# x turned in blocks by VectorE and put in place through DRAM, with the time steps moved into the exponent's bias

## The edit

x of a pair is no longer turned by TensorE. In the pair before, VectorE transposes x in blocks of 32 by 32 into `ysq`; four DMAs write the blocks to DRAM and one reads them back in place, with chunk as the innermost index, so that `turned(par)` is read with a stride of eight elements. `xs` is gone: the diagonal product takes the turned x itself, and dt enters through its logarithm, which is added to the bias of the decays' exponent, with a cap (`BIG`) in place of 1.0. `xw` is one multiplication of 1,024 columns. The two buffers swap roles from pair to pair. The order of the operations in a pair changes on TensorE, VectorE and ScalarE; the first decays are written to `ft`. Before the loop a logarithm of dt, one more turn of a table by TensorE and three steps of VectorE are added.

```diff
+BIG = 3e38
+TINY = 2.0 ** -60
...
+        def turned(par):
+            return xb[par][:, :, :].rearrange("p c n -> p (c n)").rearrange("p (n c) -> p c n", c=NCH)
+        by_block = ysq[:, :].rearrange("p (b s c) -> p c b s", b=NBLK, s=BLK)
...
+        x_d = nc.dram_tensor("x_by_time", [NBLK, BLK, NBLK, SEQ // NBLK], F32, kind="Internal").ap()
...
@@ sync, pair @@
+                sp.wait_ge(x_blocked, q + 1)
+                for a in range(NBLK):
+                    sp.dma_start(x_d[:, :, a, :].rearrange("b r f -> r b f"),
+                                 ysq[a * BLK:(a + 1) * BLK, :].rearrange("r (b f) -> r b f", b=NBLK)).then_inc(x_out, 16)
+                sp.wait_ge(x_out, 16 * NBLK * (q + 1))
+                sp.dma_start(xb[par][:, :, :].rearrange("p c n -> p (c n)"), x_d.rearrange("b r a f -> (b r) (a f)")).then_inc(x_in_place, 16)
...
@@ gpsimd, pair @@
+                pool.wait_ge(x_out, 16 * NBLK * (q + (2 if followed(g, p) else 1)))
...
@@ scalar, before the loop @@
+            act.wait_ge(dt_step, 7)
+            eng.activation(te, te, ACT.Ln).then_inc(dt_act, 1)
...
@@ scalar, pair @@
+                act.wait_ge(z_ready, START + q * 2)
+                act.wait_ge(g_kept, g * 2 + 2)
+                decays(0)
                 act.wait_ge(res_added, START + q + 1)
                 act.wait_ge(tile_added, START + g * 8 - 1)
-                decays(0)
                 if followed(g, p):
                     tap(0)
-                act.wait_ge(m_ready, q * 2 + 1)
                 decays(1)
                 if followed(g, p):
                     tap(1)
-                if followed(g, p, 2):
-                    split_hi(1, slot_no(g, p) + 1)
...
                                scale=v[:, NCOL:NCOL + 1]).then_inc(wo_hi_ready, 1)
+                if followed(g, p, 2):
+                    split_hi(1, slot_no(g, p) + 1)
...
                 act.wait_ge(y_gated, START + q)
+                if followed(g, p):
+                    silu_x(0)
                 for half in range(2):
                     act.wait_ge(proj[0], slot_no(g, p) * 2 + half + 1)
                     eng.activation(zs[:, half * HALF:(half + 1) * HALF], ft[:, half * HALF:(half + 1) * HALF],
                                    ACT.Silu).then_inc(z_ready, 1)
-                    if half == 0 and followed(g, p):
-                        silu(x_next, conv_no(g, p))
                 if followed(g, p):
                     split_hi(0, slot_no(g, p) + 1)
+                    silu_x(1)
...
@@ vector @@
+            def turn_blocks(x_t):
+                eng.transpose(by_block, x_t.rearrange("p (c b s) -> p c b s", b=NBLK, s=BLK)).then_inc(x_blocked, 1)
...
@@ vector, pair @@
                 dve.wait_ge(ydiag, START + q)
-                for half in range(2):
-                    dve.wait_ge(x_turned, q * 2 + half + 1)
-                    cs = slice(half * CPB, (half + 1) * CPB)
-                    for dst, kind in ((xs, DT), (xw, WD)):
...
                 scores(0)
                 if followed(g, p):
                     taps_of(x_next, fa, 0, cp, conv_no(g, p))
+                scores(1)
+
+                dve.wait_ge(x_in_place, 16 * (q + 1))
+                w = v[:, WD:WD + 2 * NCH].rearrange("p (c h) -> p c h", h=2)
+                eng.tensor_tensor(xb[1 - par][:, :, :].rearrange("p c (h d) -> p c h d", h=2),
+                                  turned(par).rearrange("p c (h d) -> p c h d", h=2),
+                                  w.unsqueeze(3).to_broadcast([P, NCH, 2, HEAD_DIM]), ALU.mult).then_inc(xw_ready, 1)
+
+                dve.wait_ge(wo_hi_ready, START + q + 1)
...
@@ wo_lo, then the copy and the twelve steps of the states @@
-                scores(1)
                 if followed(g, p):
                     taps_of(x_next, fa, 1, cp, conv_no(g, p))
...
                 eng.tensor_tensor(yoff[:, CH:], fn[:, CH:], yoff[:, CH:], ALU.mult).then_inc(yoff_scaled, 1)
+
+                if followed(g, p):
+                    dve.wait_ge(conv_done, conv_no(g, p) + 1)
+                    dve.wait_ge(sq_added, START + q)
+                    turn_blocks(x_next)
...
@@ tensor, pair @@
-                for half in range(2):
-                    pe.wait_ge(z_ready, START + q * 2 - 1 + half)
-                    for k in range(CPB):
-                        c = half * CPB + k
-                        ins = eng.transpose(ps_t[:, half, k * P:(k + 1) * P], x_now[:, c * CH:(c + 1) * CH], ident[:, :])
-                    ins.then_inc(x_turned, 1)
...
+                pe.wait_ge(m_ready, q * 2 + 1)
+                project(ps_t, 0, slot_no(g, p), (0,))
...
-                pe.wait_ge(xs_ready, q * 2 + 1)
+                pe.wait_ge(xw_ready, q + 1)
                 new_states(range(CPB))
-                pe.wait_ge(xs_ready, q * 2 + 2)
                 new_states(range(CPB, NCH - 1))
-                project(ps_t, 0, slot_no(g, p), (0,))
+                project(ps_t, 0, slot_no(g, p), (1,))
 
                 pe.wait_ge(s_step, q * 13 + 13)
                 for c in range(1, NCH):
                     ins = eng.matmul(fn[:, c * CH:(c + 1) * CH], st[:, c - 1, :], c_T[:, c * CH:(c + 1) * CH],
                                      start=True, stop=True)
                 ins.then_inc(yoff_done, 1)
-                project(ps_t, 0, slot_no(g, p), (1,))
...
-                        ins = eng.matmul(fy[hs, cs], xs[:, c, hs], em[:, h, cs], start=True, stop=True)
+                        ins = eng.matmul(fy[hs, cs], x_now[:, c, hs], em[:, h, cs], start=True, stop=True)
```

More of the change, by code:

```diff
@@ L33 @@
 VEC = 66
-NEG_ACS, DT, WD, DEC, DCOL, NCOL = 0, 16, 32, 48, 64, 65
+BIAS, DT, WD, DEC, DCOL, NCOL = 0, 16, 32, 48, 64, 65
 FAR = -1e30
+BIG = 3e38
+TINY = 2.0 ** -60
+BLK = 32
+NBLK = P // BLK
 SUB = 4
@@ L96, in mamba_ffn_kernel @@
         dpar = sb("dpar", [P, 2, PAIRS])
-        te, tu = (t[:, :, :].rearrange("p c n -> p (c n)") for t in (xs, xw))
+        xb = [xs, xw]
+        te, tu = (t[:, :, :].rearrange("p c n -> p (c n)") for t in xb)
+        def turned(par):
+            return xb[par][:, :, :].rearrange("p c n -> p (c n)").rearrange("p (n c) -> p c n", c=NCH)
+        by_block = ysq[:, :].rearrange("p (b s c) -> p c b s", b=NBLK, s=BLK)
         tt = ys[:, 0:PAIRS * VEC]
@@ L154, in mamba_ffn_kernel @@
         b_turned, b_kept, g_done, g_kept = sem("b_turned"), sem("b_kept"), sem("g_done"), sem("g_kept")
-        x_turned, xs_ready = sem("x_turned"), sem("xs_ready")
+        x_blocked, x_out, x_in_place, xw_ready = sem("x_blocked"), sem("x_out"), sem("x_in_place"), sem("xw_ready")
         e_ready, yoff_in = sem("e_ready"), sem("yoff_in")
@@ L241, in _ @@
             sp.dma_start(ysq[:, 0:HID], b_ffn.to_broadcast([P, HID])).then_inc(bias_in, 16)
-            sp.wait_ge(dt_step, 9)
+            sp.wait_ge(dt_step, 11)
             parts = em[:, 1, :].rearrange("p (c b i) -> p c b i", b=SUB, i=SP_ROWS)
@@ L253, in load_rows @@
                     sp.dma_start(dst, src.unsqueeze(0).to_broadcast([SP_ROWS, SUB - b, 2 * SEQ // SUB])).then_inc(rows_in, 16)
-            sp.wait_ge(dt_act, 5)
+            sp.wait_ge(dt_act, 6)
             sp.dma_start(ecs_d, zs[:, :]).then_inc(scratch_out, 16)
-            sp.wait_ge(dt_step, 11)
+            sp.wait_ge(dt_step, 14)
             sp.wait_ge(vec_kept, 2)
-            sp.wait_ge(dt_act, 7)
+            sp.wait_ge(dt_act, 8)
             sp.dma_start(vec_d, tt).then_inc(scratch_out, 16)
@@ L387, in _ @@
             pool.wait_ge(vec_turned, 1)
+            pool.wait_ge(dt_step, 7)
             eng.memset(sqs[:, :], 0.0).then_inc(sqs_clear, 1)
@@ L531, in _ @@
                 first_tap(c_T, fa, h, cpar_c)
-            act.wait_ge(dt_step, 9)
+            act.wait_ge(dt_step, 11)
             eng.activation(zs[:, :], em[:, 1, :], ACT.Exp).then_inc(dt_act, 1)
-            act.wait_ge(vec_turned, 4)
+            act.wait_ge(vec_turned, 5)
             eng.activation(te, ft, ACT.Exp).then_inc(dt_act, 1)
-            act.wait_ge(vec_turned, 5)
+            act.wait_ge(vec_turned, 6)
             eng.activation(tt.rearrange("p (q v) -> p q v", v=VEC)[:, :, DEC:DEC + 16].rearrange("p q (c h) -> p q c h", h=2),
@@ L574, in decays @@
                 def decays(h):
+                    dst = (ft, fy)[h]
                     for c in range(NCH):
                         cs = slice(c * CH, (c + 1) * CH)
-                        ins = eng.activation(fy[:, cs].rearrange("p (b i) -> p b i", b=SUB), rows[:, :, h, c, :], ACT.Exp, bias=v[:, NEG_ACS + 2 * c + h:NEG_ACS + 2 * c + h + 1])
+                        ins = eng.activation(dst[:, cs].rearrange("p (b i) -> p b i", b=SUB), rows[:, :, h, c, :], ACT.Exp, bias=v[:, BIAS + 2 * c + h:BIAS + 2 * c + h + 1])
                     ins.then_inc(e_ready, 1)
@@ L604, in pair, with silu_x @@
                                scale=v[:, NCOL:NCOL + 1]).then_inc(wo_hi_ready, 1)
+                if followed(g, p, 2):
+                    split_hi(1, slot_no(g, p) + 1)
+                def silu_x(half):
```

(71 more changed lines are left out.)

## The computation

```python
x  = silu(conv(xBC))[..., :8192].reshape(1, 1024, 128, 64)     # 128 heads of 64
dt = softplus(dt + dt_bias)
xs = x * dt[..., None]
Gm     = einsum("bcihn,bcjhn->bhcij", C, B)
Y_diag = einsum("bhcij,bcjhd->bcihd", Gm * exp(segment_sum(A * dt)), xs)
states = einsum("bckhn,bhck,bckhd->bchdn", B, exp(A_last - A_cumsum), xs)
...
@@                                                            # states are carried from chunk to chunk @@
Y_off  = einsum("bckhn,bchdn,bhck->bckhd", C, states, exp(A_cumsum))
y = (Y_diag + Y_off + D * x) * silu(gate)
return (y * rsqrt(mean over each group of y * y)) * norm_w @ out_proj_w.T
```

## The kernel as it stood

| | before |
|---|---|
| time, median of 3 (us) | 1640.73 (1640.08 to 1641.11) |
| the profiled execution: time, span (us) | 1641.51, 1639.8 |
| TensorE busy (us) | 1609.1, 98% |
| VectorE busy | 1231.1, 75% |
| ScalarE busy | 998.6, 61% |
| GpSimd busy | 799.0, 49% |
| DMA, share of 16 engines (main queue) | 31.7%, 138.37 MB |
| granted TensorE clock | 0.997 |
| chain that ended last | TensorE 93%, VectorE 2%, DMA 1% |

### Its profile

One profiled execution on the slowest core, in us unless ns is written; L12 is line 12 of the kernel. 1 busy time (PEld: TensorE's weight loads), 2 busy tenths in 40 slices (PEclk: granted clock), 3 DMA queues, 4 the chain that ended last, 5 costly groups with the idle time before them and its releaser, 6 DMA issues.

```text
span 1639.8 us, 33244 instructions
## 1 busy us (share of the span) xinstructions
PE 1609.1 (98%) x9852; PEld 1365.6 (83%) x9852; DVE 1231.1 (75%) x2231; ACT 998.6 (61%) x1971; POOL 799.0 (49%) x503
## 2 busy tenths in 40 slices
PE   4999999999999999999999999999999999999999
PEld 3788888888888888888888888888888888888887
DVE  6678874888758886688857888488874888658873
ACT  4367752777437773477636776367753777447762
POOL 4536660566405763176613676047650567306652
PEclk9999999999999999999999999999999999999999
DMA  7243421343304442044212342124330434203421
GB/s 191 93 119 104 126 60 33 90 116 102 82 12 105 111 102 61 22 123 113 84 48 62 102 122 58 46 70 132 104 85 0 111 101 119 61 23 106 125 59 52
DMA packets 95750, 140.85 MB, mean 86 GB/s; under 512 B 35696, under 2 KB 35824, under 8 KB 95600
## 3 DMA queue, kind: packets, MB, share of 16 engines
q1 hardware_dynamic: 94144, 138.37, 31.7%
q10 hardware_dynamic: 1584, 2.20, 0.4%
HBM read 135.18 MB, written 5.34 MB: 86 GB/s over the span
## 4 chain that ended last, share of the span: by engine, by line
PE 93%; DVE 2%; DMA 1%; issue 1%; ACT 1%; SPq 0%; POOL 0%; ACTq 0%; DVEq 0%; POOLq 0%
PE ps L967 47%; PE ps L1186 16%; PE ps L1153 7%; PE ps L1142 6%; PE ps L1129 6%; PE ps L1111 4%; PE ps L1073 3%; PE ps L1018 1%; DVE xc L701 1%; PE ps L986 1%; DMA rows<-inverse_scales 1%; PE ps L1171 1%; PE ps L977 0%; DMA acc<-x_dram 0%; ACT xc L454 0%
## 5 line engine op out<-in xcount | busy, mean ns | idle before, releaser
L338 POOL TENSOR_TENSOR w_lo<-w_raw,w_hi 128x512 fp32r<-128x512 f32 x145 | 185.3, 1280 | 687.1 <-ACT w_hi L450 653.4
L967 PE MATMUL ps<-xn_hi,w_hi 128*128 128x512 f32 x1160 | 472.4, 407 | 6.0 <-POOL w_lo L338 6.0
L967 PE MATMUL ps<-xn_hi,w_lo 128*128 128x512 f32 x1160 | 454.3, 392 | 0.0
L967 PE MATMUL ps<-xn_lo,w_hi 128*128 128x512 f32 x1160 | 453.0, 390 | 0.0
L578 ACT ACTIVATE ps<-rows,vec 128x128 f32<-128x128 f32 x1024 | 309.0, 354 | 81.4 <-DVE ys L902 47.6
L967 PEld LDWEIGHTS ps<-xn_hi,w_lo 128*128 128x128 f32 x1160 | 218.3, 188 | 48.3
L967 PEld LDWEIGHTS ps<-xn_hi,w_hi 128*128 128x128 f32 x1160 | 219.1, 189 | 46.3 <-issue 7.6
L967 PEld LDWEIGHTS ps<-xn_lo,w_hi 128*128 128x128 f32 x1160 | 219.4, 189 | 39.3
L913 DVE TENSOR_TENSOR y_lo<-ys,y_hi 128x512 fp32r<-128x512 f32 x112 | 90.5, 813 | 155.1 <-ACT y_hi L628 155.1
L628 ACT ACTIVATE y_hi<-ys 128x512 fp32r<-128x512 f32 x112 | 69.8, 629 | 203.1 <-PE ps L1186 203.1
L701 DVE SCALAR_TENSOR_TENSOR xc<-ps,cpar,xc 128x511 f32<-128x511 f32 (+2 forms) x234 | 174.9, 748 | 8.5 <-ACT xc L454 3.0
(11 more groups left out here) (141 smaller groups left out, 2467.5 us busy)
## 6 DMA issues: line engine op xcount, KB each, us to landing
w_raw<-w_in_dram SPq DMA_DIRECT2D x145, 256.0 KB, 3.4
yoff<-exp_cumsum SPq DMA_DIRECT2D x128, 224.0 KB, 3.6
rows<-cumsum_rows SPq DMA_DIRECT2D x64, 256.0 KB, 3.8
wo_raw<-w_out_dram SPq DMA_DIRECT2D x64, 256.0 KB, 2.7
rows<-cumsum_rows SPq DMA_DIRECT2D x64, 192.0 KB, 3.9
rows<-cumsum_rows SPq DMA_DIRECT2D x64, 128.0 KB, 3.9
rows<-cumsum_rows SPq DMA_DIRECT2D x64, 64.0 KB, 4.2
pair_vectors<-ys SPq DMA_DIRECT2D x1, 2112.0 KB, 7.4
```

Source lines behind the costliest of these rows:

```text
L338: eng.tensor_tensor(w_lo[slot][:, :], w_raw[slot][:, :], w_hi[slot][:, :].bitcast(F32), ALU.subtract).then_inc(lo_ready[slot], 1)
L967: ins = eng.matmul(dst[:, h, :], w[slot][:, kt * P:(kt + 1) * P], a[:, kt, h * HALF:(h + 1) * HALF], start=(kt == 0 and n == 0), stop=(kt ...
```

## On the chip

The kernel now needs 17.0% more time.

The kernel after the change takes 1918.8 us (median of 4, 1916.42 to 1926.0) against 1640.92 us before (median of 4 in the same comparison): a ratio of 1.1701, with a 95% interval of 1.1668 to 1.1733. It is 278 us slower.

A forecast was written before the change was run, and what follows sets the result against it. TensorE bounds pairs at 17.1 us; afterwards a 17.7 us loop through DRAM does. 1641 + 34 (56 pairs losing 0.6) - 5 (8 gaining) + 1 (longer start) = 1671 us; predicted 1668, 8 times in 10 between 1604 and 1715.

The forecast's parts named there:

- the loop: Each pair's path from turning the next x through DRAM, xw, states and C products to scaling yoff: 17.7 us.
- turn: VectorE turning the blocks of the next x, 1,024 columns, after scaling yoff: estimated at 1.2 us.
- four issues, last write landed: Four DMA writes of x, issued 0.46 us apart: fourth starts at 1.4 us, last write takes 2.8.
- read of 512 KB: One DMA reading the turned x back from DRAM, after the queue waits for the writes: 3.9 us.
- xw: VectorE forming xw, 1,024 columns, which TensorE needs for the new states: estimated at 1.2 us.
- new states to C products: TensorE's way from the new states through half of z to the C products: 4.3 us.
- C products, yoff, signals: Multiplying the states by C, 1.7 us, and scaling yoff, 1.1 us for 896 columns, plus the signals.
- reverse risk: Strided reads of the turned x slow VectorE or TensorE's weight loads, pushing the kernel to 1710 us.
- the hold between groups: At group starts no wait was forecast: the first pair's x is turned early, 8 pairs gain about 0.6, 5 us.
- the credit: Taking the turning off TensorE saves 1.09 us a pair, 70 us over 64 pairs.
- The other side: DMAs land over a microsecond sooner, the loop falls under 17.1 us, ScalarE's chain sets the pair: 1605 us.
- ScalarE's chain: ScalarE's work in a pair, from decays to silu, put at 16.5 us.

## Review

### Why it is slower, and where the prediction failed

**The main cause.** The x of the next pair has to go once through a loop that engines and DRAM share: the turn (VectorE's transposition in blocks), four DMAs to DRAM, one back, xw, the new states, half of z, the C products (the carried states times C), the scaling of yoff, the next turn. It takes 20.4 us; TensorE, which had set the pair at 17.1 us without a gap, now waits 2.0 us on average for xw, and in 51 of 64 pairs then runs at the lower clock (0.50 for 2.7 us in the one shown). That is 172 of the 278 us. With the DMAs of x alone taken out the kernel took 1696.9 us in place of 1918.8, and a pair 17.8 us. The turn by itself is not the cause: taken out alone it gave back 125 us, but with the DMAs gone already it gave back nothing (1709.8 against 1696.9 us). Nor is the trip by itself: with all DMAs in place and only the stride of eight elements taken out of the turn, of xw and of the diagonal product, a pair took 17.3 us and the kernel 1742.6. It is the trip and the doubled prices of the strided passes, one behind the other, that make the loop longer than TensorE's work. The other 99 us lie between the groups (below).

**Right: the loop, and that it would be slower than TensorE's own work.** The prediction had the same steps in the same order, and the trace's chain of waits follows them one by one. With 0.68 on slower, the way it would go was right too.

**Wrong: the size, 17.7 us a pair and 1668 us in all.** The terms of the sum, against the chain of one pair in the trace after the change:

| term | predicted us | measured us |
|---|---|---|
| turn | 1.2 | 2.15 |
| four issues, last write landed | 1.4 + 2.8 | 3.6 |
| read of 512 KB | 3.9 | 3.6 |
| xw | 1.2 | 2.0, mean 2.18 |
| new states to C products | 4.3 | 6.0 |
| C products, yoff, signals | 2.8 + 0.1 | 3.0 |

Two steps of the sum were mis-sized. First, the turn and xw were scaled from an operation on 896 adjacent columns; both move x with a stride of eight float32. With the stride alone taken away the turn fell from 2.15 to 1.23 us, xw to 1.4 to 1.6 us on average (1.22 at its shortest), and the kernel to 1742.6 us. So 1.2 would have been right for the turn without its stride, and for xw at its shortest. The prediction named strided reads as its reverse risk and gave them 1710 us. It did not price the strided write of the turn, and it put the reads outside its sum. The Trainium skill, page "SBUF — State Buffer", in the note on cachelines in the section on the DMA port swizzle, states that accesses which leave a 16-byte line pay a penalty, so that float32 may be strided by four at no cost. The traces agree for a stride of eight (the turn at 2.15 against 1.23 us); no run here tried another.

Second, the middle, from the new states to the C products, was taken from the kernel before as 4.3 us, in which TensorE never waits. After a wait of 2 us the granted clock was 0.50 for 2.7 us and the same way took 6.0 us in place of 4.3; with a wait of 1.0 us it stayed at 1.00 (in the kernel without the stride), and with waits of 1.25 and 1.58 us (in the kernel without the turn) it was 1.00 as well, and the way took 4.4 us. So a wait on the path was counted at less than it costs. The two errors add 3.5 us a pair; the DMAs, faster than estimated by 0.9 us, take some back.

**Left out: the hold between groups.** The prediction put the hold between groups at nothing; it even credited the first pair of a group with a gain of 0.6 us, because its x is turned early. That x is turned early is true (at 488 us), but it sits in the buffer that GpSimd needs for its squares until SyncE's queue, standing on a load that waits for B's silu, gets to the writes: 16.5 us for GpSimd and 9.0 for TensorE in the first close. With only these writes issued earlier the kernel took 1846.3 us, 72 less. In all, the steps from group to group took 99 us more than before; the gain that was forecast for them was 5. What lies before the first states and behind the last took 6 us more, for which the prediction had 1.

**Wrong in the credit too: taking TensorE's turning away was not worth 1.09 us a pair.** From the turning's start to the next matmul's had been 0.85 us (744.24 to 745.09), not 1.09, since it overlapped; the diagonal product gave back 0.25 by its strided weights. That leaves about 0.6 us, and by it 16.5 us of TensorE's own work in a pair; the trace of the kernel with neither the DMAs nor the turn, and with xw formed early, gives about 16.6. Even that kernel took 1672.1 us, still more than before, since TensorE waits there for VectorE twice in a pair, 0.3 us or less before the states and 0.35 before the C products in the pair shown. The other side named in the prediction was 1605 us, if the DMAs landed over a microsecond sooner than estimated. They landed 0.9 us sooner, and without them altogether the kernel stood at 1697 us. No run isolates ScalarE's chain, which the prediction put at 16.5 us.

**Not settled.** How much of the 172 us of the pairs is stride, clock or DMA can't be split into shares, since each step acts only through the one loop: within the groups the runs that take one away gave back 155 (the stride), 128 (the DMAs) and 112 us (the turn), which don't add up. No run held the clock and changed the wait alone, so the price of the clock is read from the trace of each kernel. Of the 99 us between the groups 22 are left with the writes issued earlier, and 5 without the DMAs of x; what makes up the 22 wasn't isolated. The order of the pair was tried only with x in place for free.

### What to carry to other kernels

Before work is taken off the bounding engine, close the loop that takes its place and add it up: a detour through which each iteration must pass before the next can start sets the period as soon as its steps add up to more than the engine's own work, and a wait that it puts on TensorE can cost the clock behind it as well (2 us of waiting, then 1.7 us more for the same matmuls). Price an operation by its access pattern, not by its element count alone. When a buffer is lent to a DMA, look at every place where the queue that frees it can be standing behind another wait, also at the ends of the loop.

### What the runs showed of the hardware

- TensorE's clock after the wait of each pair: in the kernel after the change 56 of the 64 waits were of 1.9 us or more, and behind 51 of them the way from the states to the C products took 5.8 us or more, behind five 4.4 to 4.5. With waits of 1.0 to 1.6 us in nearly every pair, in the kernel without the turn, it took 4.4 to 4.5 us in all 64.
- A 32 by 32 block turn of 128x1024 float32 on VectorE took 1.23 us with contiguous output and 2.15 us with a stride of eight elements.
- TensorE's weight loads of 128x64 from x took a median of 137 ns contiguous and 212 ns with the stride; 32 products went from 1.97 to 2.22 us.
- xw, 1,024 columns from SBUF, took 1.22 us at its shortest with contiguous input and 1.98 us with the stride; the medians are 1.40 and 1.57 us against 2.07 and 2.16.
- The form `wo_lo`, two operands in SBUF, took 743 ns on average before and 1,576 ns after, and GpSimd's squares 1,043 and 1,712 ns (the median, 1,040 and 1,042, hardly moved: some are lengthened, by up to 1.8 us, others not), where the two now run at the same time. The Trainium skill, page "SBUF — State Buffer", section "SBUF: two separate sides", says that a VectorE operation with two SBUF inputs and a GpSimd one that reads SBUF exclude each other for the whole instruction. The durations agree, but no run here set them apart.
